# Layer norms and the splitting of projected queries and keys moved from VectorE to GpSimd, with a new table of steps

## The edit

The remainder and the two lower parts of each projection of B and C (PROJ steps) are made by GpSimd, which reads a second, full-precision copy that ScalarE now writes from PSUM. The norms of LN and LF steps are applied by GpSimd, right behind its reciprocal root. Splits of the first attention (SPLIT steps) stay on VectorE. The list of steps is another one; its first and last lines are shown.

```diff
@@ -40,27 +40,27 @@
-K SPLIT.0 SPLIT.1 RS.qA00 RS.qA01 RS.kA0 S.A00 KC S.A00*2 RS.qA11 S.A00 S.A01 K MASK S.A00 S.A01 S.A00 S.A01
-S.A00 BSEL S.A00 RS.kA1 S.A01*3 MT.A00 S.A01*2 RS.qA10 MT.A01 S.A11 S.A10 MS.A00 U.A00 S.A10 U.A00 S.A11 S.A10
-CLEAR U.A01*2 S.A11 VA U.A01 S.A10 U.A01 S.A10 U.A00 S.A11 U.A00 PV.A01*2 S.A11 S.A10 PV.A00 MS.A01 PV.A00 TY.A0
-S.A10 S.A11 KSPLIT YT.00 BIAS WO.00 RS.kC010 RS.kC001 LN.00 S.A10 S.A11 RS.kC111 XT.00 RS.kC000 PROJ.kB0
-PROJ.qC0 MT.A10 K RS.kC011 RS.kB00 S.A11 PROJ.qB0 RS.qC01 RS.qC00 MT.A11 S.C01*2 RS.qB00 RS.qB01 S.C01 S.C00
-RS.kB01 S.B00 U.A10 S.B00*2 U.A11 S.C00 MS.A10 S.C00 S.B00 U.A10 S.B00 U.A11 S.B01 S.B00 U.A11 S.B00 S.C00
...
-PV.B10 U.B11 PV.B10 TY.C1 F.00*2 U.B11 F.01 PV.B11*4 F.00 TY.B1 F.01*2 YT.11 F.01 WO.11 F.00*3 LN.11 F.01*2 F.00
-XT.11 GATE.1 F.10 F.01 F.11 GT.00 F.11 OUT.00 F.11*3 GT.01 F.10*2 F.11 F.10*3 OUT.01 F.10*2 F.11*2 GT.10 OUT.10
-GT.11 LF.00 LF.01 OUT.11 LF.10 K*2 LF.11 K
+MASK SPLIT.0 K SPLIT.1 RS.qA00 RS.kA0 KC S.A00*2 RS.qA01 S.A00*4 RS.qA10 S.A00*2 RS.qA11 S.A01*2 CLEAR MS.A00 K
+S.A01*2 MT.A00 S.A01*3 K S.A01 K RS.kA1 MS.A01 VA U.A00 K S.A10 MT.A01 S.A11 U.A00 S.A10 U.A00 S.A11 KSPLIT
+S.A10 U.A00 S.A10 U.A01*2 PV.A00 U.A01 S.A10 S.A11 U.A01 PV.A00 RS.kC011 S.A11 PV.A01*2 TY.A0 BIAS S.A11 S.A10
+YT.00 RS.kC000 WO.00 RS.kC010 LN.00 S.A10 RS.kC100 S.A10 RS.kC111 S.A11 MS.A10 S.A11 XT.00 RS.kC001 PROJ.qC0
+RS.kC101 PROJ.kB0 MT.A10 VC.0 PROJ.qB0 RS.qC00 S.A11 RS.qC01 S.C00*2 RS.kB01 S.C00 RS.kB00 S.C01 MS.A11 RS.qB00
+S.C00*2 BSEL RS.qB01 S.B00 MT.A11 S.B00 U.A10 S.B00*2 U.A10 S.C01 U.A10 S.B01 S.B00 U.A10 S.C01 S.B00 U.A11
...
+TY.B1 F.01 F.00*2 YT.11 F.00 F.01 WO.11 F.00 F.01 F.00*2 LN.11 F.00 XT.11 GATE.1 F.01 F.10 F.11 GT.00 F.11
+OUT.00 F.10 F.11 F.10*2 F.11*2 F.10*2 GT.01 F.11 OUT.01 F.10*2 F.11 LF.01 F.11 GT.10 OUT.10 GT.11 K LF.00 OUT.11
+LF.11 K LF.10 K
@@ -231,7 +231,7 @@
         joined_of = {s[1:4]: n for n, s in enumerate(s for s in steps if s[0] == "MS" and s[1] == "B")}
         s_shift = [sem(f"shift_{n}") for n in range(NMB)]
         s_pv = sem("pv_done")
-        s_ytok, s_xres, s_var, s_rstd, s_xn = map(sem, ("y_normed", "residual_ready", "variance", "rstd", "x_normed"))
+        s_ytok, s_xres, s_var, s_xn = map(sem, ("y_normed", "residual_ready", "variance", "x_normed"))
         s_lmax, s_tanh, s_gated, s_fin, s_store = map(
             sem, ("gate_max", "tanh_done", "gated_sum", "fin_ready", "stored"))
 
@@ -390,7 +390,7 @@
                 elif kind == "RS":
                     _, name, b = s[:3]
                     side = 0 if name[0] == "q" else 1
-                    pe.wait_ge(s_parts["kC" if name == "kC" else f"{name}{b}"], 3)
+                    pe.wait_ge(s_parts["kC" if name == "kC" else f"{name}{b}"], 4 if name == "qC" else 3)
                     if name == "kA":
                         o = ring("w", s)
                         for r in range(3):
@@ -625,14 +625,6 @@
                     ins = V.bn_aggr(mv[:, b, i, :], stats[:, b, i, :])
                 ins.then_inc(s_var, 1)
 
-            def norm(b, tiles, n, dst):
-
-                dve.wait_ge(s_rstd, n + 1)
-                for i in tiles:
-                    ins = V.tensor_scalar(dst[:, i, :], z[:, b, i, :], mv[:, b, i, 0:1], rstd[:, n, i:i + 1],
-                                          ALU.subtract, ALU.mult)
-                return ins
-
             V.memset(warm[:], 0.0).then_inc(s_warm, 1)
             V.memset(words(blank[:]), 0.0).then_inc(s_blank, 1)
             V.memset(zero[:], 0.0)
@@ -734,27 +726,16 @@
                     emptied(ins, s)
                     wait_emptied(dve, s)
                     variance(b, range(QT))
-                elif kind == "LN":
-                    _, b, cross = s
-                    norm(b, range(QT), var_of[("WO", b, cross)], (x2 if cross else x1)[:, 2 * b:2 * b + 2, :]).then_inc(s_xn, 1)
-                elif kind == "PROJ":
-                    _, name, b = s
+                elif kind == "PROJ" and s[1] == "qC":
+                    b = s[2]
                     o = wait_full(dve, s)
-                    if name == "qC":
-                        dve.wait_ge(s_parts["kC"], 3)
-                    first_op = split(name, b, o[:, 0:T], 1.0 if name == "kB" else SCALE)
-                    if name == "qC":
-                        link(first_op)
-                        dve.wait_ge(cleared["vB"], 1)
-                        for i in range(QT):
-                            ins = V.tensor_tensor(head_values(v_b[:, 2 * b + i, :]),
-                                                  o[:, T + i * C:T + (i + 1) * C].rearrange("p (h d) -> p h d", d=D),
-                                                  bias_row[:, 1, :].rearrange("p (h d) -> p h d", d=D), ALU.add)
-                        emptied(ins, s)
-                    else:
-                        emptied(first_op, s)
-                        wait_emptied(dve, s)
-                    split_low(name, b, bias_col[:, PROJ_BIAS[name]:PROJ_BIAS[name] + 1])
+                    dve.wait_ge(s_parts[f"qC{b}"], 2)
+                    dve.wait_ge(cleared["vB"], 1)
+                    for i in range(QT):
+                        ins = V.tensor_tensor(head_values(v_b[:, 2 * b + i, :]),
+                                              o[:, T + i * C:T + (i + 1) * C].rearrange("p (h d) -> p h d", d=D),
+                                              bias_row[:, 1, :].rearrange("p (h d) -> p h d", d=D), ALU.add)
+                    emptied(ins, s)
                 elif kind == "GATE":
                     b = s[1]
                     t = {k: gate[:, b, n, :, :] for n, k in enumerate(
@@ -821,9 +802,6 @@
                     emptied(V.tensor_tensor(z[:, b, t, :], o[:, 0:C], xpb[:, 2 * b + t, :], ALU.add), s)
                     wait_emptied(dve, s)
                     variance(b, range(t, t + 1))
-                elif kind == "LF":
-                    _, b, t = s
-                    norm(b, range(t, t + 1), var_of[("OUT", b, t)], fin[:, 2 * b:2 * b + 2, :]).then_inc(s_fin, 1)
 
 
         @block.scalar
@@ -904,7 +882,17 @@
                     emptied(ins, s)
                 elif kind == "PROJ":
                     _, name, b = s
-                    high(name, s, b, 1.0 if name == "kB" else SCALE, bias_col[:, PROJ_BIAS[name]:PROJ_BIAS[name] + 1])
+                    scale, bias = 1.0 if name == "kB" else SCALE, bias_col[:, PROJ_BIAS[name]:PROJ_BIAS[name] + 1]
+                    cols, o = slice(b * T, (b + 1) * T), wait_full(act, s)
+                    if name == "qC":
+                        act.wait_ge(s_parts["kC"], 3)
+                    A.activation(left_of[name][:, cols], o[:, 0:T], ACT.Identity, bias=bias,
+                                 scale=scale).then_inc(s_parts[f"{name}{b}"], 1)
+                    ins = A.activation(parts_of[name][:, 0, cols], o[:, 0:T], ACT.Identity, bias=bias, scale=scale)
+                    if name == "qC":
+                        ins.then_inc(s_parts["qC%d" % b], 1)
+                    else:
+                        emptied(ins, s)
                 elif kind == "GATE":
                     b = s[1]
                     act.wait_ge(s_lmax, b + 1)
@@ -938,6 +926,13 @@
                 G.tensor_copy(parts[1], val).then_inc(done, 1)
                 pool.wait_ge(done, 2)
                 G.tensor_tensor(parts[2], val, parts[1], ALU.subtract).then_inc(done, 1)
+
+            def norm(b, tiles, n, dst):
+
+                for i in tiles:
+                    ins = G.tensor_scalar(dst[:, i, :], z[:, b, i, :], mv[:, b, i, 0:1], rstd[:, n, i:i + 1],
+                                          ALU.subtract, ALU.mult)
+                return ins
 
             link(G.memset(ident[:], 0.0))
             G.affine_select(out=ident[:], in_=ident[:], compare_op=ALU.not_equal, fill=1.0, base=0,
@@ -1027,12 +1022,30 @@
                         if r < 2:
                             link(ins)
                     ins.then_inc(s_bsel, 1)
+                elif kind == "PROJ":
+                    _, name, b = s
+                    cols, done = slice(b * T, (b + 1) * T), s_parts[f"{name}{b}"]
+                    val, parts = left_of[name][:, cols], parts_of[name][:, :, cols]
+                    high_done = 2 if name == "qC" else 1
+                    pool.wait_ge(done, high_done)
+                    if name != "qC":
+                        wait_emptied(pool, s)
+                    link(G.tensor_tensor(val, val, parts[:, 0, :], ALU.subtract))
+                    G.tensor_copy(parts[:, 1, :], val).then_inc(done, 1)
+                    pool.wait_ge(done, high_done + 1)
+                    G.tensor_tensor(parts[:, 2, :], val, parts[:, 1, :], ALU.subtract).then_inc(done, 1)
                 elif kind in ("WO", "OUT"):
                     n, b = var_of[s], s[1]
                     pool.wait_ge(s_var, n + 1)
                     i = slice(s[2], s[2] + 1) if kind == "OUT" else slice(0, QT)
```

(28 more changed lines are left out.)

## The computation

```python
def _layernorm(x, axis=-1, eps=1e-05):
    m = jnp.mean(x, axis=axis, keepdims=True)
    v = jnp.var(x, axis=axis, keepdims=True)
    return (x - m) / jnp.sqrt(v + eps)

# x (2, 256, 128), ctx_512 (2, 512, 64); 16 heads of 8 in every attention
def _L0_attn_ref(hidden_states, Wq, bq, Wk, Wv, bv, Wo, bo):     # one k/v head for 16 q heads
    q = (hidden_states @ Wq.T + bq) * SCALING
    k = hidden_states @ Wk.T
    v = hidden_states @ Wv.T + bv
    q = q.reshape(bsz, tgt_len, NUM_HEADS, HEAD_DIM)
    scores = jnp.einsum('bthd,bsd->bhts', q, k)
    probs = jax.nn.softmax(scores, axis=-1)
    ctx = jnp.einsum('bhts,bsd->bthd', probs, v)
    return ctx.reshape(bsz, tgt_len, EMBED_DIM) @ Wo.T + bo

def _L0_xattn_ref(x, cross_input, ...):
    q, k, v = _heads(x @ Wq + bq), _heads(x @ Wk + bk), _heads(x @ Wv + bv)
    att = jnp.einsum('bhqd,bhkd->bhqk', q, k) * scale            # causal
    y = jnp.einsum('bhqk,bhkd->bhqd', jax.nn.softmax(att, axis=-1), v)
    qc, kc, vc = _heads(x @ Wcq + bcq), _heads(cross_input @ Wck + bck), _heads(cross_input @ Wcv + bcv)
    attc = jnp.einsum('bhqd,bhkd->bhqk', qc, kc) * scale
    y = y + jnp.einsum('bhqk,bhkd->bhqd', jax.nn.softmax(attc, axis=-1), vc)
    return y.transpose(0, 2, 1, 3).reshape(x.shape[0], T, C) @ Wp + bp

def _L0_ffn_ref(x, Wg, W1, b1, Wo, bo):                          # top 2 of 8 experts, gated
    ...
x = _layernorm(x + _L0_attn_ref(x, ...), axis=-1)
x = _layernorm(x + _L0_xattn_ref(x, ctx_512, ...), axis=-1)
x = _layernorm(x + _L0_ffn_ref(x, ...), axis=-1)
```

## The kernel as it stood

| what | value |
|---|---|
| time, three runs | 198.16, 199.30, 201.62 us; median 199.3 us |
| profiled execution | 199.36 us, span 197.4 us |
| busy in the span: TensorE, VectorE, ScalarE, GpSimd | 179.1, 147.4, 119.0, 46.2 us |
| granted TensorE clock by 10 us from the start | 1.00, 0.52, 0.50, 0.78, then 1.00 |
| VectorE busy in each 10 us, 10 to 60 us | 4.16, 7.15, 6.19, 4.52, 7.29 us |
| VectorE busy in each 10 us, 60 to 110 us | 9.19, 8.26, 9.18, 9.58, 8.85 us |
| first part of a projection on ScalarE (L840), in the chain at 53.20 us | 0.37 us |
| chain that ended last: TensorE, VectorE, ScalarE | 73%, 12%, 8% |

### Its profile

How to read it: one execution, slowest core, us unless ns; L and a number is a source line. 1 busy time by engine, 2 the same in 40 slices (tenths; PEclk the granted TensorE clock), 3 DMA queues, 4 the chain that set the end, 5 groups by cost and what they waited for, 6 DMA issues and landing times.

```text
span 197.4 us, 4230 instructions
## 1 busy us (share of the span) xinstructions
PE 179.1 (91%) x1539; PEld 87.6 (44%) x1539; DVE 147.4 (75%) x380; ACT 119.0 (60%) x182; POOL 46.2 (23%) x153
## 2 busy tenths in 40 slices
PE   7769889977888999899999999999999999899972
PEld 3522122423445424575545344466555554454531
DVE  7834866626488987989988878777348589799982
ACT  3626026932989952728997898979985423433330
POOL 7881079940410010130000010112100002001012
PEclk9955555999999999999999999999999999999999
DMA  5800000000000000001350200000000000000001
GB/s 129 260 5 0 0 6 3 0 0 0 3 2 6 2 0 11 0 0 27 115 191 17 95 0 6 0 6 0 7 2 3 0 5 0 0 0 0 0 2 53
DMA packets 2827, 4.71 MB, mean 24 GB/s; under 512 B 376, under 2 KB 1328, under 8 KB 2808
## 3 DMA queue, kind: packets, MB, share of 16 engines
q1 hardware_dynamic: 2808, 4.46, 7.7%
HBM read 4.02 MB, written 0.26 MB: 22 GB/s over the span
## 4 chain that ended last, share of the span: by engine, by line
PE 73%; DVE 12%; ACT 8%; issue 3%; DMA 1%; POOL 1%; POOLq 0%; DVEq 0%; ACTq 0%
PE y L501 16%; PE w L573 7%; PE t L573 7%; DVE mneg L676 7%; PE w L372 5%; PE t L468 4%; PE w L357 4%; PE t L315 4%; PE t L517 3%; ACT probs L864 2%; PE t L387 2%; PE t L574 2%; PE w L574 2%; PE w L363 2%; ACT k_stack_c L901 1%
## 5 line engine op out<-in xcount | busy, mean ns | idle before, releaser
L676 DVE TENSOR_REDUCE mneg<-w 128x1 f32<-128x512 f32 (+2 forms) x128 | 78.4, 653 | 23.9 <-PE w L357 12.8
L864 ACT ACTIVATE probs<-t 128x1024 f32<-128x1024 f32 x48 | 46.9, 1027 | 5.3 <-PE t L468 2.8
L372 PE MATMUL w<-k_stack_c,q_stack_C 64*128 64x512 bf16 x64 | 20.7, 385 | 0.8 <-DVE mneg L676 0.5
L1044 POOL CAST mpart<-mneg 128x16 bf16<-128x16 f32 x12 | 2.4, 200 | 72.8 <-DVE mneg L676 49.4
L357 PE MATMUL w<-k_stack_a,q_pairs_a 128*128 128x512 bf16 x32 | 15.6, 535 | 3.4 <-ACT k_stack_a L901 3.0
L501 PE MATMUL y<-probs,v_c 128*32 128x256 f32 x256 | 17.9, 386 | 0.2 <-ACT y_sb L872 0.2
L1034 POOL TENSOR_SCALAR rstd<-mv 128x2 f32<-128x2 f32 (+1 forms) x8 | 1.8, 222 | 69.1 <-DVE mv L625 69.1
L573 PE MATMUL w<-w1T,xT 128*128 128x512 f32 x32 | 16.6, 601 | 0.0
L573 PE MATMUL t<-w1T,xT 128*128 128x512 f32 x32 | 16.6, 599 | 0.0
L815 DVE SCALAR_TENSOR_TENSOR ctx_room<-left_q,gate,ctx_room 128x256 f32<-128x256 f32 x28 | 13.6, 486 | 1.0
L468 PE MATMUL t<-q_stack_C,k_stack_c 64*128 64x256 bf16 x128 | 14.2, 272 | 0.0
(11 more groups left out here) (191 smaller groups left out, 334.8 us busy)
## 6 DMA issues: line engine op xcount, KB each, us to landing
w1T<-in_w1T SPq DMA_DIRECT2D x8, 256.0 KB, 3.2
rest<-in_rest SPq DMA_DIRECT2D x1, 772.0 KB, 7.7
bias_row<-in_rows SPq DMA_DIRECT2D x1, 384.0 KB, 6.4
ctx_room<-in_ctx SPq DMA_DIRECT2D x1, 320.0 KB, 6.3
first<-in_first SPq DMA_DIRECT2D x1, 262.5 KB, 2.9
out<-rest SPq DMA_DIRECT2D x4, 64.0 KB, 1.5
first<-in_first SPq DMA_DIRECT2D x1, 128.0 KB, 2.7
q_pairs_a<-mrow SPq DMA_DIRECT2D x8, 6.0 KB
```

What stands on the lines that cost most here:

```text
L372: last = nc.tensor.matmul(o[:], q_stack[part][half, pair, q0 + qt * P:q0 + (qt + 1) * P], k_stack_c[half, pair, b * TC:(b + 1) * TC], star ...
L676: emptied(V.tensor_reduce(out=dst, in_=src, axis=AX.X, op=ALU.max, negate=True), s)
L864: ins = A.activation(dst, o[:], ACT.Exp)
```

## A guess before measuring

VectorE was taken to set much of TensorE's pace through the attention stages, reducing every score tile. 199.3 us less 2 (VectorE's relief) and 2.5 (new table's opening) gave 194.8 us, 8 in 10 between 190.5 and 199.5 us.

## Timing with the edit

New time over old: 0.971, so faster.

The changed kernel took 193.13 us (median of four runs, 192.97 to 193.35) against 199.17 us for the kernel before in the same comparison: a ratio of 0.971, 95% interval 0.968 to 0.975. Executions of one kernel differ here in when TensorE's clock falls, so where it matters a run's mean granted clock stands beside its time: it was 0.939 in the profiled execution of the kernel before and 0.994 in that of the changed one.

What follows compares the result with a forecast made beforehand.

Steps and rivals of the forecast that it cites:

- The opening: First attention: context key projection ahead of the first scores, first score group finished before the second; estimated gain 2.5 us.
- The relief of VectorE: Attention stages: with 11.6 us of splits and norms removed, VectorE keeps reducing scores meanwhile; put at 2 us gain.
- The split: Projection splits moved to GpSimd: 1.74 us each there, 10.4 us in all; latency per split from 1.25 to about 2.1 us.
- The second copy on ScalarE: One more 256-column copy per split on ScalarE, as long as the first, 0.37 us.
- The rival way to be slower: Three splits after each norm serialize on GpSimd (5.2 against 3.8 us), TensorE waits; about 203.5 us, over 2% slower 0.13.
- The norm and the tail: Norms moved to GpSimd, given no time there; the last norm and store at the end stay about as long.

## Looking back

### Why the prediction was right, and which terms were not

The forecast was 194.8 us (190.5 to 199.5), 4.5 us less; measured were 193.1 us, 6.0 us less. The time came out near the forecast, but its main cause was not in it.

**Main cause.** The kernel became faster because TensorE's clock no longer falls to its lower level. Before, TensorE paused for 2.51 us near 9 us while ScalarE evicted the key stack, and its granted clock was then 0.50 until 34 us; after the change it is 1.00 from the start to the last matmuls. The old division of work, with nothing moved, took 193.46 us, not to be told from the changed kernel's 193.13 us, once the context key projection stood ahead of the first scores and 13 filler matmuls held the clock up; the changed kernel with that one projection put back behind the first score tile took 203.4 to 203.9 us in three of four runs, in the profiled one with the clock at 0.50 from about 10 to 35 us, and 198.8 us in the fourth (mean clock 0.956). The Trainium skill, "TensorE: Matmul & The Clock Gate", Part 1, says that the throttled clock is the default and activity releases it. On activity the runs agree: eight filler matmuls without use made the kernel before 3.4 us faster (199.27 to 195.87 us), with a mean clock of 0.965 to 0.982 and not 0.939. The default no run here shows, since every trace kept begins at the upper level.

**The opening: place right, size wrong.** The prediction gave 2.5 us to the projection's new place, as time in which VectorE no longer idles, and took the half clock as given; that the clock would stay up was not in it. The first output projection began 9.5 us earlier (47.06 to 37.57 us). In the old division with the clock held it began at 40.62 us: about 6.4 us came with the moved projection and the clock, and 3.1 us are the rest of the new order up to there.

**The relief of VectorE: not found.** Two microseconds were forecast for 11.6 us taken off VectorE. With all of the work left on VectorE, the clock held and the old order of steps, the kernel took 193.46 us, 0.3 us more than the changed one. In the new table with equal fillers and a full clock, the kernel took 199.7 us with the work moved, 199.9 us with the splits back on VectorE and 200.0 us with norms and splits back: 0.2 to 0.4 us. (The 25 fillers made these kernels 6.5 us longer, most of them where the splits stand, so they may hide work of VectorE.) The division does matter through the clock: with norms and splits back and the fillers in, the clock held in two runs (200.0 and 200.2 us) and fell in two (213.2 and 216.2 us), and the new table with the old division and no added fillers took 208.7 us; there TensorE waited up to 1.1 us for VectorE between splits, and its clock fell near 53 and 94 us. Nor can the division go with any table: with the old one, two GpSimd steps moved earlier, it took 220.5 us, TensorE waiting 7.8 us for maxima, most of which stood behind splits in GpSimd's queue, with a mean clock of 0.873.

**The split: right, but for the copy.** It was priced at 1.74 us on GpSimd, from rows of like operations, and takes 0.67 + 0.40 + 0.67 us. The second copy on ScalarE was put at 0.37 us and takes 0.47 us: 0.37 us was only the part of the first copy that stood in the chain, whole it took 0.47 us before as well. The rival way to be slower, that TensorE waits for splits with nothing else ready, did not happen: in the changed kernel no wait of TensorE's matmuls ends with a split on GpSimd.

**The norm and the tail: wrong.** That the last norm and store take about as long was said without a row for the operation, and the norms on GpSimd got no price. A norm piece takes 0.82 to 0.87 us on GpSimd against 0.34 us on VectorE. TensorE's waits for the norm rose from 0.2 to 2.3 us, and from the last output projection to the end it is 6.2 us and not 4.9 us (191.2 - 184.98; 197.4 - 192.46). With the last norms reordered and back on VectorE, and the rest left as changed, the kernel took 191.8 us, 1.4 us less than the changed one. The Trainium skill, "GPSIMD Engine Reference", section 4.1, calls one-input elementwise operations on GpSimd roughly line-rate; here this one, with two scalars per partition, took 2.4 times VectorE's time.

**The sum.** A lead of 9.5 us, less 2.0 us on the way to the last output projection, less 1.3 us in the tail, gives 6.2 us. Two errors, an opening that was too small and a relief and tail that were too good, met near the right time; that is luck. The 2.0 us are not settled: the longer norm waits (2.1 us) are as large, but with all norms back on VectorE the kernel took 194.9 us, and 193.53 us in its one run at a clock of 0.994, so the norm's place did not give them back. The orders also differ in what is done by the first output projection: the changed kernel then has 11 of the second batch's 16 score tiles of the first attention behind it and two selections of context keys, the kernel before 13 and none. So the lead there is not one at equal work.

### What to carry to other kernels

Read the row of the granted clock before sharing out the work: where it stands at its lower level after a pause, find what TensorE waited for at that pause, and bring useful work, or else fillers, to exactly there. Moving work to an idle engine and ordering the steps are one decision: here each without the other cost 4% and 11%. Price an operation on its new engine by a row of that operation, and leave the last, exposed one on the faster engine.

### What the runs showed of the hardware that was not expected

- One step in another place moves the time by far more than the pause that it leaves: 193.1 us with the context key projection ahead of the first score tile, 203.4 to 203.9 us in three runs and 198.8 us in a fourth with it behind. The pause for the key stack was 1.30 us there, and 2.51 us in the kernel before.
- The same kernel (new order, old division, 25 fillers) took 200.0 and 200.2 us with a mean clock of 0.997, and 213.2 and 216.2 us with one of 0.913 and 0.902.
- What a filler costs depends on where it stands: 13 in TensorE's waits among the first attention's scores went with the lowest time of the old division (193.46 us), while 25 in the changed kernel, whose clock was already held, cost 6.5 us, 0.26 us each.
- On GpSimd a 128x128 subtract and multiply with two per-partition scalars took 0.82 to 0.87 us, more than a two-input addition of the same size in the same trace (0.45 us).
